# An eight-core chain of four graph layers: constants built on chip, layer 3 kept in degree order, its ranks taken through W1, a branch for each engine, new orders, and identity multiplications in TensorE's gaps

## What was changed

- The identity, triangular and index matrices are made by VectorE and GpSimd (`cs`, `ms`) from one small table rather than loaded, and the second copy of the adjacency (`adj_rows`, 512 KB) is gone: degrees come from a TensorE multiplication (`dg`).
- The rank difference of layer 2's thinning (`near`) is formed by TensorE (`nr`) and ScalarE (`ab`), which leaves VectorE one comparison per graph in `dr` rather than a subtraction and two comparisons.
- Turn 0 of layer 0 sums its scaled messages on TensorE as turn 1 already did (`za`, `zb` leave the fast order).
- Layer 3 works in degree order: `ds` permutes `adjD`, and `x2s` puts x2 in degree order into the PSUM bank. `y2e` and the turn back (`c4` by `PTf`) are gone.
- The weighed ranks go straight through W1 into the hidden bank (`hx`, `hr`) rather than by `ax`, `o2e`, `c2`. Weights are copied to SBUF by ScalarE (`wv`); ranks 0 and 4 are multiplied by GpSimd, the other seven by VectorE, and the finished ranks start before the sort ends.
- Layers 2 and 3 of turn 1 are done in two halves of two graphs at the end (`c4:0@1`, `c4:1@1`, ...).
- `ck` comes early, and each engine branches at the end of its own list.
- `kw` now takes a count and writes a free bank of the ring: 9 steps with 28 multiplications in all, where there were 80. The opening ones on zeros (`wu`) go from 14 to 7. All orders are new.

The diff, cut to its core:

```diff
 TENSOR_ORDER = """
...
-    c3@0 c2@1 c4@0 c3@1 c4x@1 c4@1 c6@0 c6@1 ck@0"""
...
+    ck@0 x2s@0 wr:1@1 kw:2@1 b1@1 b2x@1 kw:1@1 b2@1 wr:2@1 ds@0 ds@1 g2:0@1 g2:1@1 hx@0 hr:0@0 b3@1 kw:2@0 hr:4@0
+    hr:6@0 hr:8@0 hr:1@0 hr:5@0 hr:2@0 hr:3@0 hr:7@0 kw:5@0 c4@0 hx@1 kw:10@1 hr:0@1 x2s:0@1 kw:2@0 c6@0 hr:4@1 hr:6@1
+    hr:8@1 hr:1@1 hr:5@1 hr:2@1 hr:3@1 hr:7@1 x2s:1@1 c4:0@1 c4:1@1 kw:4@1 c6:0@1 kw:1@1 c6:1@1"""
...
 VECTOR_ORDER = """
...
+    so:48-54@0 nx:1@1 r1@1 r2@1 so:54-60@0 so:60-66@0 wg:6@0 wg:8@0 wg:1@0 wg:5@0 wg:2@0 wg:3@0 wg:7@0 so:0-6@1 wg:4@0
+    so:6-12@1 so:12-18@1 so:18-24@1 so:24-30@1 so:30-36@1 so:36-42@1 so:42-48@1 wg:0@1 so:48-54@1 so:54-60@1 wg:4@1
+    nx:2@0 wg:6@1 so:60-66@1 wg:8@1 wg:1@1 wg:5@1 wg:2@1 wg:3@1 wg:7@1 nx:3@0 nx:2-0@1 nx:2-1@1 nx:3-0@1 nx:3-1@1"""
...
-            sp.dma_start(adjR[:, :, :], adj_rows).then_inc(rows_in, 16)
...
-            def ax(t, f):
-
-                pe.wait_ge(s["weighed"], given(t, len(WFILLS), f + 1))
-                at = PZ[t.b][:, 0:C].rearrange("p (c n) -> p c n", c=PAIRS)
-                for r in WFILLS[f]:
-                    last = add(at[:, :, 0:RCAP[r]], ident, ranked(t, r))
...
+            def hr(t, r):
+
+                if r in POOL_RANKS:
+                    pe.wait_ge(s["pool_weighed"], given(t, len(POOL_RANKS), POOL_RANKS.index(r) + 1))
+                else:
+                    pe.wait_ge(s["weighed"], given(t, len(DVE_RANKS), DVE_RANKS.index(r) + 1))
+                for a in range(2):
+                    h = slice(64 * a, 64 * a + 64)
+                    at = hid(t, a).rearrange("p (c n) -> p c n", c=PAIRS)
+                    last = add(at[:, :, 0:RCAP[r]], w1t[h, a, :], ranked(t, r)[h, :, :])
+                    if r == LAST_RANK:
+                        last.then_inc(s["hf_ps"], 1)
...
-            def kw(t, k):
-
-
-                pe.wait_ge(s["x1"], given(t))
-                for _ in range(IDLE_WORK):
-                    new(PQ[t.b][:, :], identb, to_graphs(identb))
+            def kw(t, count):
+
+                which, last = idle_at[idle[0]]
+                idle[0] += 1
+                if last:
+                    pe.wait_ge(s[last[0]], last[1])
+                for _ in range(count):
+                    new(ring[which][:, :], identb, to_graphs(identb))
...
-                for g in range(G):
-                    last = add(cols(PA[t.b], g, D), PTf[t.b][:, g, :], y2[t.b][:, g, :])
+            def c4(t, a=None):
+
+                pe.wait_ge(s["hT"], given(t, 2, 2 if a is None else a + 1))
+                for g in range(G)[half_of(a)]:
+                    last = add(cols(second(t, a), g, D), hT[t.b][:, g % 2, g // 2, :], raw[:, 2, :])
...
+            def wgp(t, r):
...
+                V.tensor_tensor(ranked(t, r), ranked(t, r), weights_of(t, r), ALU.mult).then_inc(s["pool_weighed"], 1)
...
+        def general_path(engine, steps, order):
+
+            engine.wait_ge(over_c, 1)
+            any_over = engine.value_load(overi[0:1, 0:1], min_val=0, max_val=8192)
+            with engine.If(any_over > 0):
...
-        any_over = nc.values_load(overi[0:1, 0:1], min_val=0, max_val=8192)
-        with nc.If(any_over > 0):
```

More of the change, by code:

```diff
@@ L58 @@
 WFILLS = ((0, 1), (2, 3), tuple(range(4, RANKS)))
+WAT = [PAIRS * sum(RCAP[:r]) for r in range(RANKS + 1)]
+POOL_RANKS = (0, 4)
 INV, AMP, ATT, DEN1, EPSD, RATIO, UNRATIO, MASK, RDEN, RDEN1 = range(10)
 NF = 10
-IDENT, PLACE, THR = 0, 128, 256
+THR = 0
 MISC = THR + (K0 + 1) * G
[L67 to L71, removed]
+NOT_MEMBER, EPS_COL, STEP_COL, CAP_COL, ONE_COL, INDEX, LN_COL = range(MISC, MISC + 7)
+COLSEL = MISC + 7
+CF = COLSEL + 32
+SEL_ROWS = 64
+BIAS_ROWS = (0, 64, 96)
 NETWORK = (
@@ L152, in plan_sort, with finished @@
     return steps, side
-IDLE_WORK = 2
+def finished(steps, ends):
+    last = [0] * RANKS
+    for k, (is_min, a, sa, b, sb_, width, needs) in enumerate(steps):
+        for wire, side in ((a, sa), (b, sb_), (a, sa) if is_min else (b, 1 - sb_)):
+            if wire < RANKS and side == ends[wire]:
+                last[wire] = k
+    return last
+STEPS, ENDS = plan_sort()
+LAST_STEP = finished(STEPS, ENDS)
+DVE_RANKS = [r for r in sorted(range(RANKS), key=lambda r: LAST_STEP[r]) if r not in POOL_RANKS]
+LAST_RANK = DVE_RANKS[-1]
 class Turn:
@@ L253, in adj_kernel @@
         overi = sb("overi", [1, 1], I32)
[L255 to L267, removed]
+        thr = consts_at[:, THR:MISC].rearrange("p (k g) -> p k g", g=G)
+        not_member, eps, ones_f, index, ln_eps = (consts_at[:, k:k + 1] for k in (
+            NOT_MEMBER, EPS_COL, ONE_COL, INDEX, LN_COL))
+        step_at = consts_at[0:32, STEP_COL:STEP_COL + 1]
+        cap0 = consts_at[0:KR0, CAP_COL:CAP_COL + 1]
+        colsel = consts_at[:, COLSEL:CF].bitcast(BF16).rearrange("p (a s) -> p a s", a=2)
+        onesb = ones_row[:, 0:1]
         rowgraph = rowsel[:, 0:G * 128].rearrange("p (g n) -> p g n", g=G)
@@ L327, in adj_kernel @@
         xo = each("xo", [128, G, D])
-        steps, ends = plan_sort()
+        steps, ends = STEPS, ENDS
         C = G * D
@@ L368, in late, with halves, half_of, second @@
             return t.b * per + (per if k is None else k)
-        def summed_by_pe(t):
-            return t.n == TURNS - 1
+        def halves(t, a=None):
+            return (1, 3, 4, 5)[t.n] - (a == 0)
+        def half_of(a):
+            return slice(0, G) if a is None else slice(a, G, 2)
+        def second(t, a):
+            return PA[1 - t.b if a == 1 else t.b]
+        def third(t, a):
+            return (PZ if a == 1 else PQ)[t.b]
         def flat(ap):
@@ L478, in kc, with dg @@
                 last.then_inc(s["count_ps"], 1)
+            def dg(t):
+                pe.wait_ge(adj_in[t.b], 16)
+                pe.wait_ge(consts_in, 16)
+                for g in range(G):
+                    last = new(PQ[t.b][:, g:g + 1], adjT[t.b][:, g, :], ones_f)
+                last.then_inc(s["deg_ps"], 1)
             def lv(t):
@@ L497, in rk, with nr @@
                 last.then_inc(s["rank_ps"], 1)
+            def nr(t):
+                pe.wait_ge(s["rank"], given(t))
+                pe.wait_ge(mats, 4)
+                add(PZ[t.b][:, :], negid, to_graphs(umx)).then_inc(s["near_ps"], 1)
             def so1(t):
@@ L615, in yc @@
                 pe.wait_ge(s["ys"], given(t, PAIRS, h + 1))
-                for c in range(PAIRS):
-                    for f in range(2):
-                        last = add(half(t, h)[:, c * 3 * D:c * 3 * D + D], ident, ys[:, h, c, f, :])
+                for f in range(2):
+                    last = add(messages_out(t)[h], ident, ys[t.b][:, h, :, f, :])
                 last.then_inc(s["z0_ps"], 1)
@@ L634, in half, with yx, ym @@
                 return (PZ if h else PQ)[t.b]
+            def yx(t):
+                pe.wait_ge(s["mTs"], given(t))
+                pe.wait_ge(wok, 2)
+                pe.wait_ge(s["apart"], given(t))
+                for c in range(PAIRS):
+                    for h in range(2):
+                        at = slice(64 * h, 64 * h + 64)
+                        (add if c else new)(cols(half(t, h), c, 3 * D), xT[t.b][at, c, :], bdx[at, :])
+            def ym(t, h):
+                pe.wait_ge(bias_ok, 2)
+                for c in range(PAIRS):
+                    add(half(t, h)[:, c * 3 * D:c * 3 * D + D], ones_row[:, :], bias_part[:, 1, :])
+                for c in range(PAIRS):
+                    add(cols(half(t, h), c, 3 * D), mT[t.b][:, 2 * c + h, :], flat(raw[:, 3:6, :]))
             def ya(t, h):
@@ L735, in wr, with hid, hx, ds @@
                 done.then_inc(s["w_ps"], 1)
-            def ax(t, f):
-                pe.wait_ge(s["weighed"], given(t, len(WFILLS), f + 1))
-                at = PZ[t.b][:, 0:C].rearrange("p (c n) -> p c n", c=PAIRS)
-                for r in WFILLS[f]:
-                    last = add(at[:, :, 0:RCAP[r]], ident, ranked(t, r))
-                last.then_inc(s["o2_ps"], 1)
+            def hid(t, a):
+                return (PZ if a else PQ)[t.b][:, 0:C]
+            def hx(t):
+                pe.wait_ge(s["xT2"], given(t))
+                pe.wait_ge(s["adjDs"], given(t))
+                if t.n == 0:
+                    pe.wait_ge(over_c, 1)
+                for a in range(2):
+                    h = slice(64 * a, 64 * a + 64)
+                    new(hid(t, a), w1t[h, a, :], flat(x2T[t.b][h, :, :]))
+            def hr(t, r):
[3 more added lines that the diff above has]
+                    pe.wait_ge(s["weighed"], given(t, len(DVE_RANKS), DVE_RANKS.index(r) + 1))
+                for a in range(2):
+                    h = slice(64 * a, 64 * a + 64)
+                    at = hid(t, a).rearrange("p (c n) -> p c n", c=PAIRS)
+                    last = add(at[:, :, 0:RCAP[r]], w1t[h, a, :], ranked(t, r)[h, :, :])
+                    if r == LAST_RANK:
+                        last.then_inc(s["hf_ps"], 1)
+            def ds(t):
+                pe.wait_ge(s["Pf"], given(t))
```

(81 more changed lines are left out.)

496 lines of the change are left out of this document (241 added, 255 removed).

## The program it belongs to

```python
# layer 0 (PNA): mean, max, min, std over neighbours, times 1, log-degree amp, att, then W_post
h_mod = h_i @ W_pre[:D] + h_j @ W_pre[D:] + b_pre
m_all = concat([m, m * (log_deg / 4.86), m * (4.86 / log_deg)])      # m = mean, max, min, std
x = layernorm(x + concat([x, m_all]) @ W_post + b_post)
# layer 1
x = layernorm(x + adj @ (x @ weight) + bias)
# layer 2: neighbours of nodes with over 10 of them are thinned (in both directions); then
# per node and feature a weighted sum of the 0.25, 0.5 and 0.75 quantiles of its neighbours
sv  = sort(where(valid, x[:, None], big), axis=2)
agg = sum(wt * (gather(sv, lo) * (1 - frac) + gather(sv, hi) * frac) for tau, wt in ...)
x = layernorm(x + (relu((x + agg) @ W1 + b1) @ W2 + b2) * mask)
# layer 3
A = adj + eye
x = layernorm(x + (A @ x) / A.sum(-1, keepdims=True))
```

## Where the time went without the edit

| | us |
|---|---|
| time, median of 3 runs (lowest, highest) | 115.32 (114.54, 115.74) |
| profiled execution: span of the slowest core, core 4 | 114.0 |
| profiled execution: spans of the 8 cores | 109.2 to 114.0 |
| busy: TensorE, VectorE, ScalarE, GpSimd | 96.5, 71.6, 48.5, 27.9 |
| identity multiplications (`pna<-constb`, 80) | 18.9 |

### Its profile

How to read it: one execution, slowest core, us unless ns; L and a number is a source line. 1 busy time by engine, 2 the same in 40 slices (tenths; PEclk the granted TensorE clock), 3 DMA queues, 4 the chain that set the end, 5 groups by cost and what they waited for, 6 DMA issues and landing times.

```text
span 114.0 us, 1978 instructions; the slowest of 8 cores (109.2 to 114.0 us)
## 1 busy us (share of the span) xinstructions
PE 96.5 (85%) x616; PEld 60.4 (53%) x620; DVE 71.6 (63%) x327; ACT 48.5 (43%) x163; POOL 27.9 (25%) x73
## 2 busy tenths in 40 slices
PE   6453986999999999999999999999999999986000
PEld 2031555934656866456667654444466679875000
DVE  0046699966868974665705997999899970024200
ACT  2221465678775677666476414240000121754200
POOL 3264788972774000000087000000000000000000
PEclk9995555699999999999999999999999999996555
DMA  2969600000000000000000000000000000000210
GB/s 46 208 146 337 176 0 0 9 3 0 0 0 0 3 0 6 0 0 0 3 0 6 0 0 0 0 0 6 0 3 0 0 0 0 6 0 0 74 32 3
DMA packets 2011, 3.04 MB, mean 27 GB/s; under 512 B 497, under 2 KB 1396, under 8 KB 1996
## 3 DMA queue, kind: packets, MB, share of 16 engines
q1 hardware_dynamic: 1702, 2.55, 8.2%
q10 hardware_dynamic: 294, 0.32, 1.2%
HBM read 2.60 MB, written 0.26 MB: 25 GB/s over the span
## 4 chain that ended last, share of the span: by engine, by line
PE 78%; DMA 7%; ACT 4%; DVE 2%; issue 1%; SPq 1%; DVEq 0%
PE pna L466 23%; PE ring L463 14%; PE rest L463 11%; PE pna L463 7%; DMA adjT<-adj_cols_dram 7%; PE ring L466 6%; PE adj L463 6%; PE adj L466 5%; PE rest L466 5%; ACT sq L971 2%; PE pna L590 1%; DVE linkT L1218 1%; ACT parts L896 0%; ACT st L1041 0%; ACT key L864 0%
## 5 line engine op out<-in xcount | busy, mean ns | idle before, releaser
L466 PE MATMUL pna<-constb 128*128 128x512 bf16 x80 | 18.9, 380 | 0.0
L466 PEld LDWEIGHTS pna<-constb 128*128 128x128 bf16 x80 | 7.5, 100 | 8.2 <-issue 0.7
L1479 DVE TENSOR_TENSOR hot<-slot 128x32 f32<-128x32 f32 (+5 forms) x34 | 8.8, 291 | 4.0 <-ACT slot L1010 4.0
L463 PE MATMUL ring<-hot,parts 128*128 128x328 bf16 (+1 forms) x45 | 10.6, 341 | 0.3 <-issue 0.2
L1387 DVE TENSOR_TENSOR slot<-slot 128x32 f32<-128x32 f32 (+5 forms) x36 | 8.5, 287 | 1.4 <-ACT slot L947 0.9
L1443 DVE RECIPROCAL st<-st 128x4 f32<-128x4 f32 x8 | 1.4, 178 | 12.0 <-ACT st L1041 12.0
L947 ACT ACTIVATE slot<-ring 128x512 f32<-128x512 f32 (+1 forms) x16 | 7.9, 515 | 1.7 <-PE ring L463 1.7
L1479 DVE TENSOR_TENSOR slot<-slot 128x32 f32<-128x32 f32 (+5 forms) x34 | 8.4, 272 | 0.0
L1005 ACT ACTIVATE x2T<-rest 128x256 f32<-128x256 f32 x2 | 0.8, 383 | 15.9 <-PE rest L463 15.9
L1155 POOL TENSOR_TENSOR adjD<-constf,rows 128x512 f32<-128x512 f32 x2 | 2.1, 1038 | 21.5 <-DVEq L1413 21.5
L466 PE MATMUL ring<-all_zero 128*128 128x512 bf16 x14 | 5.8, 556 | 1.0 <-DVE all_zero L1275 1.0
(11 more groups left out here) (238 smaller groups left out, 229.5 us busy)
## 6 DMA issues: line engine op xcount, KB each, us to landing
adjT<-adj_cols_dram SPq DMA_DIRECT2D x2, 256.0 KB, 6.1
adjR<-adj_rows_dram SPq DMA_DIRECT2D x1, 512.0 KB, 10.1
weights<-w_rest_dram SPq DMA_DIRECT2D x1, 480.5 KB, 8.5
xT<-x_t_dram SPq DMA_DIRECT2D x2, 128.0 KB, 6.1
out_dram<-xo SPq DMA_DIRECT2D x2, 128.0 KB, 1.8
constb<-consts_b_dram ACTq DMA_DIRECT2D x1, 176.5 KB, 5.0
table<-tables_dram SPq DMA_DIRECT2D x1, 160.0 KB, 7.7
constf<-consts_f_dram SPq DMA_DIRECT2D x1, 159.0 KB, 5.5
```

Source lines behind the costliest of these rows:

```text
L463: return nc.tensor.matmul(*a, start=False, stop=True, skip_group_check=True, **k)
L466: return nc.tensor.matmul(*a, start=True, stop=True, skip_group_check=True, **k)
L1479: mark(("sort", t.n, k), V.tensor_tensor(low if is_min else wire(t, b, 1 - sb_, width), low, high, ALU.min if is_min else ALU.max))
```

## Measured

Change in run time: -8.3%.

The new kernel took 105.81 us (median of 4 runs, 105.17 to 106.62) against 114.93 us (114.49 to 115.74) for the kernel before in the same call. The ratio is 0.9168, 95% interval 0.9087 to 0.9249: 9.1 us were saved. Medians and ranges here are of all executions, while ratios and intervals leave out those in which one half of the cores ran longer than the other at a lower clock, or which took over 1.5% longer than the kernel's fastest. The profiled execution has a span of 104.2 us in its slowest core, core 7, and 99.3 to 103.5 us in the others.

What follows compares the result with a forecast made beforehand. TensorE looked like the bound, but from about 61 us identity multiplications filled it and VectorE set the time. The sum was 115.3 - 6 - 2.5 - 1 - 3 = 102.8 us; predicted 102.5, between 98 and 108.

Steps and rivals of the forecast that it cites:

- the tail: From the last weighing's end to the last output, 13.3 us: shorter steps there together save about 6 us.
- the end of the program: From last output to end of span, 6.9 us: a branch per engine on a flag already known should save 2.5.
- the front: Nothing starts before the adjacency lands, 7.47 us after its issue; less loaded beside it should save 1 us.
- VectorE's path: VectorE loses subtraction, half the comparisons, message scaling and four rank products but makes matrices; with new orders, some 3 us.
- Up to the end of the ReLU copy: First part of the tail, 4.6 us: adding ranks through W1 as they come should cut it to about 1.5.
- Behind the ReLU copy: Rest of the tail, 8.6 us: dropping y2's copy and the turn back, and working in halves, should give 5.5.
- this risk: TensorE's clock, at 0.50 where it paused, could take back part of the saving, as fewer fillers leave longer gaps; no size.
- The prediction's way to no gain: TensorE at half clock for most of the second half, all savings but the end lost: 116 us; thought unlikely.

## Afterwards

### Why the prediction was right in direction and short in its sum

The kernel went from 114.9 to 105.8 us, ratio 0.917 (0.909 to 0.925). Forecast were 102.5 us, between 98 and 108. The sum behind it was four savings: 6 us in the tail, 2.5 at the end of the program, 1 at the front, 3 on VectorE's path. Measured between the slowest cores of the two profiled executions (spans 114.0 and 104.2 us) they were 4.0, 3.0, -0.1 and 2.8 (2.2 between the first gather and the sort, 0.6 in the sort). Two steps failed: the tail was sized too large, as two table loads were missed, and the front gained nothing. The 3 us on VectorE's path nearly came out, but not for the reason given; that the size fits is luck.

**The main cause of the gain: the two ends behind the sort.** From the last rank product to the last output it took 13.3 us before and 9.3 after, from there to the end of the span 6.8 and 3.8: 7.0 of the 9.7 us. This is where the prediction looked for most of it.

**The tail: forecast 6 us, measured 4.0 in the slowest core and 1.8 to 2.5 in the cores whose clock fell.** The parts named were right. Up to the end of the ReLU copy 4.6 us became 2.0 (forecast 1.5), and putting the ranks through the identity again made the tail 1.0 to 1.7 us longer. Behind the ReLU copy 8.6 us became 7.3, where 5.5 was forecast. What was missed is an Ln with no reader that moved into ScalarE's tail. It and the Sqrt behind it load a table of 1.28 us each; without the Ln the tail fell by 2.3 us, from 9.3 to 7.0. The second part is the clock. In five of eight cores it fell to 0.50 while TensorE took the last ranks through W1, in core 0 after a stretch of 2 us in which it was busy for 0.72; that tail is 1.5 us longer. The prediction named this risk. With all 28 identity multiplications left out the tail took 12.2 to 12.8 us in every core. The prediction's way to no gain, a low clock through most of the sort, did not come about: the clock was 0.98 to 1.00 there, and without the identity multiplications, at 0.87 to 0.90, the sort took no longer.

**The end of the program: forecast 2.5 us, measured 3.0.** From the last output to the end of the span it is 3.7 to 3.9 us in all cores, against 6.3 to 7.0. That it is the early flag with a branch for each engine follows from the diff and the traces alone.

**The stretch ahead of the sort: 2.2 us, from TensorE's order and padding, not from VectorE's load.** The prediction had read that TensorE does the real work there and VectorE only half, but looked for the saving in VectorE's load. The stretch from the first link matrix to the first gather, and from there to the first sorting step, in the slowest core before and in the slowest core after (window and its us, then busy us of TensorE, its weight loads, VectorE, ScalarE and GpSimd, the granted clock and the DMA):

```profile
6.26:22.64 16.38, 12.39 (x69) 8.60 (x71) 12.55 (x48) 7.11 (x20) 12.08 (x29) 0.58 0.37 110
22.64:61.22 38.58, 38.12 (x247) 23.42 (x250) 24.44 (x111) 26.72 (x73) 12.69 (x31) 1.00 0.01 1
```

```profile
12.35:22.73 10.38, 9.99 (x65) 8.74 (x65) 7.51 (x31) 5.02 (x13) 5.95 (x13) 1.00 0.00 1
22.73:59.10 36.37, 32.39 (x252) 21.89 (x252) 27.21 (x118) 30.98 (x92) 12.97 (x35) 1.00 0.01 2
```

From the first gather on, TensorE's busy time fell by 5.7 us and VectorE's rose by 2.8, and the sort began 2.2 us sooner. The first gather is here TensorE's first one-hot multiplication for layer 0. Two runs show what the order has to do with it. In the old kernel, with both halves of turn 0's gather for layer 2 ahead of turn 1's work and nothing else changed, the sort began 2.1 us sooner behind the first gather (36.5 us, not 38.6), as much as in the new kernel. Yet that kernel was 1.5% slower (1.0148, 1.0072 to 1.0224): the sorting stretch grew from 32.6 to 35.6 us, as VectorE waited longer for turn 1 and its first sorting steps met GpSimd's products. In the new kernel, with half of that gather put behind five of turn 1's steps, the sort began 4.8 us later and the kernel took 112.1 us. The padding to 128 rows is worth another 1.5 us of the same stretch: without it the new kernel took 37.8 us there, not 36.3. Each of the two would give most of the 2.2 us, so something else in the new lists takes about 1.4 us back; what, stays open. In the new kernel the sort doesn't pay for the order (32.1 us). That this is because work was taken off TensorE is read from the traces and was not tried alone. Some of turn 1's products of layer 0 come behind the start of the sort now (16 products with the means in this stretch before, 8 after; 16 with the turned order, 8 after), and a fill of 328 columns in the gathers takes 0.56 us with a selection over 128 rows and 0.67 with one over 64.

**The front: forecast 1 us saved, measured nothing in the slowest core.** The prediction took a transfer of the adjacency, 7.47 us long, as what the start waits for, and less loaded beside it as a gain. That transfer was turn 1's; turn 0's link matrix had been ready at 6.3 us. In the new kernel it was ready at 12.3 us, 6.1 us later, while the way from it to the first gather fell from 16.4 to 10.4 us.

The loss: VectorE makes seven small matrices ahead of the link matrix, from a table that landed between 4 and 7 us in the eight cores, and where it came late GpSimd's 4.5 us of memsets ran at the same time. One 128x128 operation took 2.12 us there. Without these memsets (and the padding they serve) it took 0.25 us, the latest link matrix of any core was done at 8.9 us and the latest first gather began at 19.3 us, not 22.7. The time stayed (105.4 us): the gathers' selection over 64 rows cost 1.5 us up to the sort, and in that run the clock fell in the tails of the latest cores. The order of VectorE's list, in the diff, was there to be read; how late the table lands in the worst core was not.

The gain: in the slowest core before, TensorE ran most of that way at half its clock. Four multiplications for the same tile, in core 0 before, core 4 before and core 7 after:

```profile
10.67 0.71 PE L463 MATMUL pna<-wpre,xT 128*128 128x128 f32 x4
```

```profile
12.07 1.22 PE L463 MATMUL pna<-wpre,xT 128*128 128x128 f32 x4
```

```profile
16.91 1.06 PE L496 MATMUL pna<-wpre,xT 128*128 128x128 f32 x4
```

Core 0 before needed 11.8 us from the link matrix to the first gather, the others 14.0 to 17.1; after, all needed 10.4 to 11.5. Besides, seven multiplications on zeros stood there before (2.7 to 3.6 us of TensorE) and none does now. How the 6.0 us divide between the rate, these multiplications and the shorter work on VectorE (12.6 and 7.5 us) stays open.

### What to carry to other kernels

Put the marks between stages where both kernels have done the same work. Counted from the link matrix, the stretch up to the sort seems 8.2 us shorter; counted from the first gather it is 2.2, and the difference is only a link matrix that came late. An order of work has to be priced at both places: the gather moved ahead won 2.1 us for one turn and cost 3.0 in the sorting stretch, until the new lists had less work on TensorE there. Look through each in-order list for steps that change an engine's state (a function of another table) and have no reader, above all in the tail. With 8 cores the time is that of the slowest; here the two slowest were those whose first small table landed last, so what the first step waits for, and what runs beside it, should be as little as possible.

### What the runs showed of the hardware

- A small VectorE operation beside a GpSimd memset: the same 128x128 bf16 comparison took 2.12 us while a memset of 2.23 us ran, 0.25 us without it. The Trainium skill (SBUF — State Buffer, section "SBUF: two separate sides") describes a port pair that VectorE's two-port operations and GpSimd share as an exclusive lock, held for a whole instruction. By that rule, the trace agrees: the operation ended at 9.21 us, as the first of two memsets did at 9.16, though it had begun at 7.09. Not every operation is held: one of 128x128 with two tensor inputs took 0.29 us while the second memset ran.
- A table load took 1.28 us each time, five of them after and two before. The Trainium skill (ScalarE: Activation LUTs, section "What ACT_TABLE_LOAD costs") gives 1283 ns for any set, and the trace agrees. The 1380 ns of drain that the section adds for every switch is not seen here: from the end of the ReLU copy at 93.13 us to the start of the Ln at 94.44 it is 1.31 us, load included.
- A multiplication over 64 rows held the following one over 128 rows off for 0.24 to 0.25 us, one over 128 rows for 0.14, at the same 328 columns; over 56 rows, in the kernel before, it was 0.24. Zeros in the unused rows were faster than leaving them out.
- The granted clock fell to the lower of its two levels (1.2 of 2.4 GHz) in the tail, in five of eight cores while the last ranks went through W1. With the 28 identity multiplications it was back at 1.00 from 89 to 95 us (core 0); without them it stayed at 0.50 from 80 us to the end in core 2, and from 84 to 94 us in core 4. The same pause of 1.28 us was followed by a fall in core 0 and not in core 7.
- The recorded clock does not show every slow stretch. In core 7 before it stands at 1.00 from 10 to 15 us, yet four multiplications of 128 columns in f32 took 1.22 us, as in core 4, where it stands at 0.50, and not 0.71 as in core 0.
